# Text query and key projections moved between the image units of an attention, and matrix passes into free banks in two gaps of TensorE

### What is the reference?

```python
def _L1_attn_ref(x, W_attn, W_proj):
    B, T, C = x.shape
    H = 12
    D = C // H
    q, k, v = jnp.split(x @ W_attn, 3, axis=-1)
    # q, k, v to (B, H, T, D)
    att = jnp.einsum('bhqd,bhkd->bhqk', q, k) * jax.lax.rsqrt(D)
    att = att * causal + (1.0 - causal) * MASK_VALUE
    att = _softmax(att, axis=-1)
    y = jnp.einsum('bhqk,bhkd->bhqd', att, v)
    return y.transpose(0, 2, 1, 3).reshape(B, T, C) @ W_proj
```

### Which lines change?

- The text chunks of the query and key projection (8 groups of two matmuls, 308 columns each) leave the stretch before the values and go into steps 0, 1, 2, 3, 4, 6, 8 and 10, one group each.
- Image units and the first two text units are weighed into bank 6 alone; bank 7 holds projections and turns until step 10.
- VectorE divides unit u-2 before it takes the maxima of unit u+1, in steps 2 to 9; it did so after them.
- Thirteen matmuls of 128 x 512 (`keep_busy`), whose results nobody reads, stand in front of the slots of layer 0, behind the semaphore of the last row mark.
- Eight more stand behind those slots, each behind one more addition of the combine.

```diff
+        QK1_AT = {0: (1, 0, 0), 1: (1, 0, 1), 2: (1, 1, 0), 3: (1, 1, 1), 4: (2, 0, 0), 6: (2, 0, 1), 8: (2, 1, 0), 10: (2, 1, 1)}
+        TWO_BANKS = IMG_UNITS + 2
+        def weigh_bank(u):
+            return 6 if u < IMG_UNITS else 6 + u % 2
+        def spare_bank(s):
+            return 7 if s < TWO_BANKS else 6 + (s + 1) % 2
...
             for u in range(STEPS):
                 if 1 <= u < AFTER_UNITS:
                     turned_max(u)
+                if u in QK1_AT and QK1_AT[u][1] == 0:
+                    c, _, h = QK1_AT[u]
+                    off, N, _ = CHUNK1[c]
+                    act.wait_ge(q1_ps, 4 * c + h + 1)
+                    for z in range(2):
+                        A(qm[:, z, h, off:off + N], PS[0:HC, spare_bank(u), 0:N], ACT.Copy, scale=qmask[:, z:z + 1]).then_inc(q1_act, 1)
...
             for u in range(STEPS):
+                if 2 <= u < TWO_BANKS:
+                    divide(u - 2)
+                if u in QK1_AT and QK1_AT[u][1] == 1:
+                    keys(QK1_AT[u][0], QK1_AT[u][2], spare_bank(u))
                 if u + 1 < AFTER_UNITS:
                     row_max(u + 1)
...
-                if 2 <= u < AFTER_UNITS + 2:
+                if TWO_BANKS <= u < AFTER_UNITS + 2:
                     divide(u - 2)
...
+            def keep_busy(bank, count):
+                for _ in range(count):
+                    mm(PS[:, bank, :], ident[:], wsh[:, 4 * HID:4 * HID + 512], start=True, stop=True, skip_group_check=True)
...
             pe.wait_ge(imp_read, 1)
-            slots(0, first_experts(0))
+            first = first_experts(0)
+            pe.wait_ge(ld_sh, 16)
+            pe.wait_ge(rows_set[0], 3)
+            keep_busy(0, 13)
+            slots(0, first)
             pe.wait_ge(ld_a1, 64)
+            pe.wait_ge(dn_sb[0], NSLOT)
+            for n in range(8):
+                pe.wait_ge(added[0], n + 1)
+                keep_busy(5, 1)
...
             def scores(u):
                 t, b, h = UNITS[u]
+                if u in (IMG_UNITS, IMG_UNITS + B):
+                    c = 1 + (u - IMG_UNITS) // B
+                    pe.wait_ge(q1_act, 4 + 4 * c)
+                    pe.wait_ge(q1_dve, 2 + 2 * c)
...
             def weigh(u):
                 pe.wait_ge(p_mask, u + 1)
-                if u >= 2:
-                    pe.wait_ge(att1, u - 1)
+                if u >= 1:
+                    pe.wait_ge(att1, u if u <= IMG_UNITS else u - 1)
...
+                if 1 <= u <= TWO_BANKS:
+                    if u - 1 in PROJECT_AT:
+                        pe.wait_ge(h3, PROJECT_AT[u - 1] + 1)
+                    else:
+                        c, s, h = QK1_AT[u - 1]
+                        if s == 0:
+                            pe.wait_ge(q1_act, 4 * c + 2 * h + 2)
+                        else:
+                            pe.wait_ge(q1_dve, 2 * c + h + 1)
+                if u in QK1_AT:
+                    query_key1(*QK1_AT[u], spare_bank(u))
```

More of the change, by code:

```diff
@@ L691, in _ @@
                 done = need
[L692 to L696, removed]
+                if c == 0:
+                    for h in range(2):
+                        act.wait_ge(q1_ps, h + 1)
+                        for z in range(2):
+                            A(qm[:, z, h, 0:N], PS[0:HC, h, 0:N], ACT.Copy, scale=qmask[:, z:z + 1]).then_inc(q1_act, 1)
             act.wait_ge(v_ones1, 2)
@@ L728, in _ @@
                     turned_max(u)
+                if u in QK1_AT and QK1_AT[u][1] == 0:
+                    c, _, h = QK1_AT[u]
+                    off, N, _ = CHUNK1[c]
+                    act.wait_ge(q1_ps, 4 * c + h + 1)
+                    for z in range(2):
+                        A(qm[:, z, h, off:off + N], PS[0:HC, spare_bank(u), 0:N], ACT.Copy, scale=qmask[:, z:z + 1]).then_inc(q1_act, 1)
                 if u in TURN_AT:
-                    tp_evac(TP_ATT1 + TURNS.index(TURN_AT[u]), TURN_AT[u], xnT, 6 + (u + 1) % 2)
+                    tp_evac(TP_ATT1 + TURNS.index(TURN_AT[u]), TURN_AT[u], xnT, spare_bank(u))
                 if u < AFTER_UNITS:
@@ L1104, in _, with keys @@
             dve.wait_ge(ld_a1, 64)
[L1105 to L1111, removed]
+            def keys(c, h, bank):
+                dve.wait_ge(q1_ps, 4 * c + 2 + h + 1)
+                bs, ks = (slice(0, B), slice(0, NP_)) if c == 0 else (slice(4 * c - 4, 4 * c), slice(NP_, NK))
+                dst = kT1[:, h, :].rearrange("p (b n) -> p b n", b=B)[:, bs, ks]
+                V.tensor_copy(dst, PS[0:HC, bank, 0:CHUNK1[c][1]].rearrange("p (b n) -> p b n", n=ks.stop - ks.start)).then_inc(q1_dve, 1)
+            for h in range(2):
+                keys(0, h, 2 + h)
             def row_max(u):
@@ L1128, in divide @@
                     dve.wait_ge(att1, u - 1)
-                step(V.reciprocal(rec[:, u % 2, 0:N], PS[0:HC, 6 + u % 2, 128:128 + N]))
-                V.tensor_tensor(out=attT1[:, h, off:off + N], in0=PS[0:HC, 6 + u % 2, 0:N], in1=rec[:, u % 2, 0:N],
+                step(V.reciprocal(rec[:, u % 2, 0:N], PS[0:HC, weigh_bank(u), 128:128 + N]))
+                V.tensor_tensor(out=attT1[:, h, off:off + N], in0=PS[0:HC, weigh_bank(u), 0:N], in1=rec[:, u % 2, 0:N],
                                 op=ALU.mult).then_inc(att1, 1)
@@ L1149, in _ @@
                     dve.wait_ge(y1_ps, t + 1)
-                    V.tensor_tensor(out=H[0:P, t, :], in0=PS[0:P, 6 + (u + 1) % 2, 0:C], in1=H[0:P, t, :], op=ALU.add).then_inc(h3, 1)
-                if 2 <= u < AFTER_UNITS + 2:
+                    V.tensor_tensor(out=H[0:P, t, :], in0=PS[0:P, spare_bank(u), 0:C], in1=H[0:P, t, :], op=ALU.add).then_inc(h3, 1)
+                if TWO_BANKS <= u < AFTER_UNITS + 2:
                     divide(u - 2)
@@ L1525, in _, with query_key1 @@
             pe.wait_ge(imp_read, 1)
-            slots(0, first_experts(0))
-            pe.wait_ge(ld_a1, 64)
-            n, done = 0, 0
-            for ci, (off, N, need) in enumerate(CHUNK1):
+            first = first_experts(0)
[3 more added lines that the diff above has]
+            slots(0, first)
+            pe.wait_ge(ld_a1, 64)
+            pe.wait_ge(dn_sb[0], NSLOT)
+            for n in range(8):
+                pe.wait_ge(added[0], n + 1)
+                keep_busy(5, 1)
+            def query_key1(c, s, h, bank):
+                off, N, _ = CHUNK1[c]
+                for k in range(2):
+                    last = mm(PS[0:HC, bank, 0:N], wat[:, k, s * C + h * HC:s * C + (h + 1) * HC], xnT[:, k, off:off + N],
+                              start=(k == 0), stop=(k == 1))
+                last.then_inc(q1_ps, 1)
+            done = 0
+            for c, (_, _, need) in enumerate(CHUNK1):
                 for t in TILES[done:need]:
@@ L1534, in _ @@
                 done = need
[L1535 to L1548, removed]
+                if c == 0:
+                    pe.wait_ge(tp_out, TP_XN2 + need)
+                    for s in range(2):
+                        for h in range(2):
+                            query_key1(0, s, h, 2 * s + h)
             def three(x, i):
@@ L1621, in weigh @@
                 pe.wait_ge(p_mask, u + 1)
-                if u >= 2:
-                    pe.wait_ge(att1, u - 1)
-                if u + 1 in PROJECT_AT:
+                if u >= 1:
+                    pe.wait_ge(att1, u if u <= IMG_UNITS else u - 1)
+                if u > IMG_UNITS and u + 1 in QK1_AT:
+                    pe.wait_ge(q1_dve, 6)
+                if u > IMG_UNITS and u + 1 in PROJECT_AT:
                     pe.wait_ge(h3, PROJECT_AT[u + 1] + 1)
-                if u + 1 in TURN_AT:
+                if u > IMG_UNITS and u + 1 in TURN_AT:
                     pe.wait_ge(tp_out, TP_ATT1 + TURNS.index(TURN_AT[u + 1]) + 1)
@@ L1633, in weigh @@
                             for i in range(3):
-                                last = mm(PS[32 * i:32 * i + 32, 6 + u % 2, c0 + 64 * k:c0 + 64 * k + 64],
+                                last = mm(PS[32 * i:32 * i + 32, weigh_bank(u), c0 + 64 * k:c0 + 64 * k + 64],
                                           one_img if ones_ else vi[:, 2 * t + k, 3 * h + i, :],
@@ L1637, in weigh @@
                     else:
-                        o = PS[:, 6 + u % 2, c0:c0 + NS]
+                        o = PS[:, weigh_bank(u), c0:c0 + NS]
                         for i in range(3):
@@ L1664, in _ @@
                     pe.wait_ge(masks_set, 2)
-                    pe.wait_ge(q1_act, 12)
-                    pe.wait_ge(q1_dve, 6)
+                    pe.wait_ge(q1_act, 4)
+                    pe.wait_ge(q1_dve, 2)
                     causal(0)
@@ L1683, in _ @@
                     weigh(u - 2)
-                if u in TURN_AT or u in PROJECT_AT:
+                if u >= TWO_BANKS and (u in QK1_AT or u in PROJECT_AT or u in TURN_AT):
                     pe.wait_ge(att1, min(u - 2, AFTER_UNITS))
+                if 1 <= u <= TWO_BANKS:
[9 more added lines that the diff above has]
+                    query_key1(*QK1_AT[u], spare_bank(u))
```

(4 more changed lines are left out.)

### Where does the old version spend its time?

The page is one execution under the profiler, slowest core; times in us unless marked ns, Lnnn a source line. Parts: engine busy times, 40 slices in busy tenths (PEclk is TensorE's granted clock), DMA queues, the critical chain, the costliest instruction groups (busy, mean ns, idle before and its releaser), DMA issues.

```text
span 655.9 us, 14725 instructions
## 1 busy us (share of the span) xinstructions
PE 548.0 (84%) x5758; PEld 449.7 (69%) x5759; DVE 222.5 (34%) x575; ACT 168.9 (26%) x433; POOL 162.0 (25%) x240
## 2 busy tenths in 40 slices
PE   4899898671069999729999999999989899999990
PEld 2547568561059999614677888887634789999990
DVE  2570101767001222071234343242353334333323
ACT  3236550120023333203411111212211123333230
POOL 6241210122743333320031110111037012222221
PEclk9979997855559999959955555555679999999996
DMA  7999231010211212194000000000302011111105
GB/s 267 312 273 235 116 137 61 1 73 18 77 42 55 59 55 60 43 359 179 1 3 2 2 2 2 2 2 2 145 31 77 13 31 49 42 43 43 45 26 171
DMA packets 30529, 51.77 MB, mean 79 GB/s; under 512 B 4300, under 2 KB 25059, under 8 KB 29329
## 3 DMA queue, kind: packets, MB, share of 16 engines
q1 hardware_dynamic: 25873, 41.73, 20.5%
q0 software_dynamic: 4608, 9.35, 4.4%
HBM read 36.87 MB, written 14.21 MB: 78 GB/s over the span
## 4 chain that ended last, share of the span: by engine, by line
PE 75%; DVE 8%; issue 6%; DMA 5%; POOL 3%; ACT 2%; SPq 1%; DVEq 0%; POOLq 0%
PE PS L1487 10%; PE PS L1467 7%; PE PS L1472 7%; PE PS L1711 5%; PE PS L1477 4%; PE PS L1574 4%; DMA arena<-in_wt 3%; PE PS L1545 3%; PE PS L1278 3%; PE PS L1645 3%; PE PS L1452 2%; POOL Xs L466 2%; PE PS L1696 2%; PE PS L1303 2%; PE PS L1211 2%
## 5 line engine op out<-in xcount | busy, mean ns | idle before, releaser
L482 POOL DMA_INDIRECT Ys<-arena,dest x50 | 48.8, 976 | 145.2 <-ACT arena L656 144.3
L1487 PE MATMUL PS<-arena 128*128 x400 | 73.8, 328 | 0.0
L1041 DVE COPY arena<-arena 96x1024 f32 (+1 forms) x50 | 41.2, 825 | 83.3 <-PE PS L1467 78.6
L1487 PEld LDWEIGHTS PS<-arena 128*128 128x128 f32 x400 | 64.4, 192 | 0.4 <-issue 0.3
L649 ACT ACTIVATE arena<-PS 128x512 f32<-128x512 f32 x50 | 29.9, 597 | 105.1 <-PE PS L1477 65.2
L1467 PE MATMUL PS<-arena 96*128 96x128 f32 x400 | 52.4, 287 | 1.0 <-ACT arena L638 1.0
L1467 PEld LDWEIGHTS PS<-arena 96*128 96x128 f32 x400 | 51.1, 203 | 1.9 <-ACT arena L638 1.9
L1472 PE MATMUL PS<-arena 128*128 128x128 f32 x400 | 48.9, 275 | 1.8 <-ACT arena L642 1.8
L1472 PEld LDWEIGHTS PS<-arena 128*128 128x128 f32 x400 | 47.4, 192 | 2.4 <-ACT arena L642 2.3
L1452 PE MATMUL PS<-ident,arena 128*96 128x128 f32 (+1 forms) x100 | 21.3, 296 | 32.4 <-DMA arena<-Xs 30.7
L466 POOL DMA_INDIRECT Xs<-xnd,place x36 | 35.4, 983 | 46.1 <-DVE place L997 35.8
(11 more groups left out here) (223 smaller groups left out, 964.5 us busy)
## 6 DMA issues: line engine op xcount, KB each, us to landing
arena<-in_m_w SPq DMA_DIRECT2D x8, 1152.0 KB, 10.6
arena<-in_m_w SPq DMA_DIRECT2D x8, 896.0 KB, 10.0
arena<-Xs SPq DMA_DIRECT2D x50, 96.5 KB, 1.9
Xs<-blank SPq DMA_DIRECT2D x4, 1158.0 KB, 12.5
arena<-in_wt SPq DMA_DIRECT2D x4, 960.0 KB, 14.2
arena<-Ys SPq DMA_DIRECT2D x16, 192.0 KB, 3.6
arena<-in_xT SPq DMA_DIRECT2D x4, 512.0 KB, 13.3
wsh<-in_sh_w SPq DMA_DIRECT2D x1, 1408.0 KB, 14.2
```

The source lines that it names most:

```text
L482: pool.indirect_dma_start(out=Ys, out_offset=bass.IndirectOffsetOnAxis(ap=dest[:, j % 4:j % 4 + 1], axis=0), in_=ys[:, j % 2, :], in_offse ...
L1041: V.tensor_copy(ws[k][0:RW[k], z, :], arena[0:RW[k], bass.ds(e + (WBASE[k]), W1[k])]).then_inc(staged[k], 1)
L1487: last = mm(PS[:, 4 + z, 0:C], hact[:, z, 128 * it:128 * it + 128], w, start=(it == 0), stop=(it == HT - 1))
```

### How long did it take before?

| quantity | before |
|---|---|
| median of three runs | 655.41 us |
| profiled execution, time | 657.6 us |
| profiled execution, span of the core | 655.9 us |
| mean granted TensorE clock | 0.798 |
| TensorE busy (PE), share of the span | 548.0 us, 84% |
| weight loads (PEld) | 449.7 us, 69% |
| VectorE (DVE) | 222.5 us, 34% |
| ScalarE (ACT) | 168.9 us, 26% |
| GpSimd (POOL) | 162.0 us, 25% |

### Faster or slower?

Faster: a run takes 9.6% less time than it did.

The kernel with the change takes 595.34 us (median of four executions, 590.89 to 602.93) against 656.3 us for the kernel before, timed beside it. The profiled execution counts as a slow one (602.93 us, over 1.5% above the fastest); by the other three the ratio is 0.9043, with a 95% interval of 0.8971 to 0.9115. That is faster by about 61 us, far beyond the 638 us that were predicted and outside the range. The profiled execution has a span of 601.2 us.

What follows compares the result with a forecast made beforehand. TensorE was taken to bound the kernel where the change acts, partly through half clock. From 655.4 us, minus 4.5 (dispatch gap), 2.5 (combine gap) and 10 (move and attention clock) gave about 638 us, range 627 to 653.

Steps and rivals of the forecast that it cites:

- the attention's clock: Layer 1's attention: dense pieces hold full clock for most image steps; minus 10 us in all, including the projections' move.
- The moved projections: Before the value products: about 10 us leave that stretch; 8 us enter steps 0 to 10 at full clock, 16 at half.
- The thirteen passes: Dispatch gap before layer 0's slots: clock raised early, half-clock work shrinks by 5.5 us, start a microsecond late; net minus 4.5 us.
- The eight passes: Combine gap: matmuls from about 280.5 to near 290 let the image projections run at full clock; minus 2.5 us.
- The way to slower: Attention and slots: clock falls as before, single bank costs 0.5 us a step, passes delay 3 us; 659 us; slower 0.08.
- sound rival: Attention: the clock falls as before, and the move of the text projections then costs 6 us; slower overall had 0.08.

### Why was the prediction wrong: the clock holds by itself once it is past the first steps?

The main cause of the measured gain is the clock of TensorE in layer 1's attention. Before, it fell to half (1.2 GHz) within 4 us of the end of the value products, in the second step of the attention, and came back only when the attention was over. With the change it stays full (2.4 GHz) through all 24 units. The profiled times show where the gain lies: from the second to the last of the 24 row maxima the attention took 119.1 us before and 80.0 with the change, 39 us of it. The stretch from the experts' results to the first maxima gave 12 us, the part after the attention 6 (9 to 11 in the other four kernels whose clock held), the slots of layer 0 gave 3, and 1 was lost between the first and second maxima.

That wide matmuls in the first steps hold the clock is shown by adding them and nothing else: with the text projections put back ahead of the values the kernel took 649.3 us; with four of their eight groups computed once more in steps 0 to 3, results unread, it took 597.9 us, and the stretch from the second to the last maxima went from 119.1 to 76.1 us.

**The failing step.** The forecast was 638 us, and the term that failed is the one for the attention's clock. The prediction let the clock hold "for most of the image steps", at best until step 11, where the added wide matmuls end. It counted 10 us for move and clock together, with at most 19 us off the half-clock steps. That took the half clock of the text units as a property of those units. It is not: the steps from 12 on, which contain no moved projections, ran at full clock in the trace of the change and at half in the trace before. At full clock these steps hold it; at half they do not raise it. With wide matmuls in steps 0 to 3 alone the clock was still full in all later steps. Nothing that the prediction quotes shows that the same steps can run at either level, but the size at stake stood in the trace of before: 119 us from the second to the last maxima, all at half but the first 3, of which 39 went away. To forecast a clock, price both ends: what the whole stretch costs if it never falls, and what if it falls at once.

**The size of a held step.** Not all of a step halves. The fifteen intervals between maxima of text units went from 90.2 us to 56.6, a factor of 0.63. At half clock the chain of waits in text steps ran through TensorE alone; at full clock VectorE's maxima (1.04 us, line 1138), which take as long as before, are waited for. The chain of waits of the kernel after, which runs through them in these text steps; columns are start, duration, what:

```profile
363.60 1.05 DVE arena L1138
364.64 0.04 issue
364.69 0.27 PE PS L1625
364.96 0.26 PE PS L1684 x6
...
365.90 0.33 PE PS L1595 x3
366.23 0.68 PE PS L1615 x12
366.90 0.02 issue
366.93 1.05 DVE arena L1138
```

**The moved projections.** Foreseen: 10 us off the stretch ahead of the values, 8 us into the steps at full clock. With the move but without the passes that stretch was 8.1 us shorter. A group (four records of 308 columns) keeps TensorE busy for 1.2 to 1.3 us, 10.1 us for eight. It costs less than that: with repeats in four steps instead of eight the second to the last maxima took 76.1 us instead of 79.4, 0.8 us a group. Mechanism right, sizes near.

**The thirteen passes.** Foreseen: a first turn one microsecond late, 5.5 us regained, net 4.5. Measured from the rank matmuls to the reading back of the slots' results: the first turn came 1.04 us late, the slots were 4.3 us shorter, net 3.3 us (3.0 with the passes alone). The clock came up about 6 us after the passes began (0.77 over 180 to 185), where 5 were foreseen. Right, and a little too large.

**The eight passes.** Foreseen 2.5 us. The whole change had 3.7 us less in the combine and the image projections than the change without its passes. With the text projections ahead of the values as before, the stretch from the experts' results to the first maxima, 41.3 us before, took 38.3 to 38.7 in three traces with the passes where the clock stayed up, and 40.4 in two where it fell again at about 290. So they gave 2.5 to 2.9 us when their clock lasted, and 0.9 when it did not. In the two traces TensorE waited 1.8 and 1.9 us for the first turn, in the other four 0.6 to 1.4. The prediction named no such second fall. Together the two sets are worth 5 to 8 us: 649.9 us against 655.3 for the passes alone, 595.3 against 603.8 as what the change loses without them. Those last two were timed beside different executions of the kernel before, whose medians lie 1 us apart.

**After the attention.** Not in the prediction: 6.2 us less from the last maxima to the end, and 9 to 11 us less in the other four kernels whose attention ran at full clock. In the two others whose attention ran at half it was the same as before to 0.2 us. The stretch now begins at full clock (1.00 over 400 to 410), where before the clock was 0.50 up to 465 us.

**The way to slower.** One bank for weighing and the division ahead of the maxima were feared to cost 0.5 us a step. At half clock, with both in place and the projections ahead, the second to the last maxima took 119.1 us, as before to 0.1 us. At half clock it costs nothing; at full clock no run separates it. The sum was also wrong: 655.4 with 5 us for the bank and 3 for the passes gives 663 us and not 659, and 669 with the 6 us that the move was to cost if the clock fell. That fall itself was a sound rival: it came in the kernel that has everything but wide matmuls in the steps.

The Trainium skill, "TensorE: Matmul & The Clock Gate", section "What's actually happening", says that the throttled state is the default and activity releases it. By that, both gaps behave as the traces show: 0.50 after idle stretches and full again 6 us into the first set of passes and 3 us into the second. The same page of the Trainium skill, section "Why this matters for your kernels", traces a clock that drops in mid-kernel to pauses of TensorE between bursts. This case differs: the clock fell among matmuls mostly of 32 rows whose pauses were 0.49 and 0.64 us, and the measurement decides. The kernel with the change pauses for 0.54 and 0.38 us at the same places and keeps its clock, so a pause of half a microsecond does not bring it down by itself. What stays open is which property of the added matmuls holds it: they lengthen the busy stretches around the pauses, and they occupy 96 rows rather than 32. Matmuls of 32 rows and the same duration in the same steps would tell; that was not tried, nor were repeats in steps 0 and 1 alone.

### What carries over to other kernels?

Look for the place where the clock falls, not for the places where it is low. A stretch at half clock may be able to hold full clock if it gets there, and then a few microseconds of wide matmuls at its entrance are worth far more than filling all of it: here 5 us of unread work saved 51. Real work that has slack, such as projections not needed until later units, does it at almost no cost: the move took 8.1 us off the stretch ahead. Compare the same instructions in two kernels, or the times of many executions: a kernel whose time has two clusters, 613 and 655 us here, may have such a stretch.

### What did the runs show of the hardware?

- The granted clock stayed at either of two levels, 1.2 or 2.4 GHz, for tens of microseconds on the same kinds of instructions: in text units, 170 records in 10 us at 0.50 and 265 at 1.00, with PE busy 10.00 and 9.69 of 10 us. A busy PE row does not tell which.
- In three traces it fell within 4 us of the first step of the attention, which is mostly matmuls of 32 rows by 64 or 128 columns, though the longest pause was 0.64 us. It had held through the first scores, which stand among the value products. Four groups of 1.2 to 1.3 us, 96 rows by 308 columns, in the first four steps kept it up in the trace of the kernel with no more than these and in the four traces of kernels with six or eight. The fifteen executions of these kernels that have no trace had mean clocks of 0.891 to 0.932 and times to match, against 0.795 to 0.829 where it fell.
- After eight passes of 128 x 512 the clock fell again at about 290 us in two of six traces, where TensorE then waited 1.84 and 1.90 us for the first turn. In the other four it waited at most 1.42 us there, and the clock stayed at 1.00.
- By their mean clock (0.886 and 0.883 against 0.80) two of 18 executions of the kernel before held it by themselves; no run here shows why.
